# Attention prologue: second batch projected before the first scores, its scores placed between the first batch's transposes

### Which function is being tuned?

```python
attn = einsum('bqd,bkd->bqk', q, k) / sqrt(D)      # scores
attn = softmax(attn, axis=-1)
out  = einsum('bqk,bkd->bqd', attn, v) @ w_proj + b_proj
x = layernorm(x + out)                             # 16 x 512 x 128
x = layernorm(x + ffn(x))                          # gate, 8 experts, residual MLP
```

### What does the change do?

The second batch's low part is now subtracted on VectorE, its projection is issued ahead of the first scores into bank 7, and its `zH` and `zL` are made before the first exponentials and row maxima. Its twelve score matmuls are split by block and put between the transposes of the first batch, which fixes the first step by hand on TensorE and ScalarE. Six filler matmuls go away, and VectorE's split of the residual weights moves from the first step to the second.

```diff
--- before.py
+++ after.py
@@ -389,9 +389,10 @@
                 pe.matmul(psum[1][:, 0:1], w_raw[:, 1], b_q, start=True, stop=True).then_inc(prep_mm, 1)
                 keep_busy(6)
 
-                def scores(b, u):
-                    pe.wait_ge(zL_ready, b + 1)
-                    for j in range(J):
+                def scores(b, u, blocks):
+                    if blocks[0] == 0:
+                        pe.wait_ge(zL_ready, b + 1)
+                    for j in blocks:
                         wait(pe, prob_ready, J * (b - 1) + j + 1)
                         q = slice(j * P, (j + 1) * P)
                         pe.matmul(psum[j][:], zH[:, u, q], xtH[:, u], start=True, stop=False)
@@ -473,23 +474,23 @@
                 pe.matmul(psum[0][:], aH[:], xtL[:, 0], start=False, stop=True).then_inc(z_done, 1)
                 pe.wait_ge(vp_loaded, 16)
                 pe.matmul(psum[4][:, 0:D], w_raw[:, 2], w_raw[:, 3], start=True, stop=True).then_inc(prep_mm, 1)
+                pe.wait_ge(xtL_ready, 2)
+                pe.matmul(psum[7][:], aH[:], xtH[:, 1], start=True, stop=False)
+                pe.matmul(psum[7][:], aL[:], xtH[:, 1], start=False, stop=False)
+                pe.matmul(psum[7][:], aH[:], xtL[:, 1], start=False, stop=True).then_inc(z_done, 1)
                 pe.wait_ge(prep, 2)
                 pe.wait_ge(prep_g, 4)
                 pe.matmul(psum[5][:, 0:D], bv_b[:], w_raw[:, 3], start=True, stop=False)
                 pe.matmul(psum[5][:, 0:D], ones_row[0:1, :], bproj_row[:], start=False, stop=True).then_inc(prep_mm, 1)
-                keep_busy(6)
 
                 def step(i, u):
                     v = 1 - u
-                    if real(i):
-                        scores(i, u)
+                    if i > 1:
+                        scores(i, u, range(J))
                     if real(i - 1):
                         values(i - 1, v, range(J))
-                    if real(i + 1):
+                    if i > 0 and real(i + 1):
                         project(i + 1, v)
-                    if i == 0:
-                        pe.wait_ge(prep, 8)
-                        pe.wait_ge(consts_loaded, 16)
                     if i == 3:
                         pe.wait_ge(prep, 10)
                     if real(i - 3):
@@ -507,7 +508,17 @@
                     if real(i):
                         turn_probs(i, u, (2, 3))
 
-                schedule(pe, step)
+                scores(0, 0, range(J))
+                pe.wait_ge(prep, 8)
+                pe.wait_ge(consts_loaded, 16)
+                turn_probs(0, 0, (0, 1))
+                scores(1, 1, (0, 1))
+                turn_probs(0, 0, (2,))
+                scores(1, 1, (2,))
+                turn_probs(0, 0, (3,))
+                scores(1, 1, (3,))
+                for i in range(1, NB):
+                    step(i, i % 2)
                 values(NB - 1, 1, (0,))
                 rank(NB - 3, 1)
                 values(NB - 1, 1, (1, 2, 3))
@@ -550,7 +561,8 @@
                 def z_high(b, u):
                     act.wait_ge(z_done, b + 1)
                     wait(act, scores_done, J * (b - 1))
-                    act.activation(zH[:, u], psum[0][:], ACT.Identity, bias=c_z[:]).then_inc(zH_ready, 1)
+                    act.activation(zH[:, u], psum[7 if b == 1 else 0][:], ACT.Identity, bias=c_z[:])\
+                        .then_inc(zH_ready, 1)
 
                 def exps(b, u):
                     for j in range(J):
@@ -593,6 +605,13 @@
                 x_high(1, 1)
                 act.wait_ge(prep, 6)
                 z_high(0, 0)
+                z_high(1, 1)
+                exps(0, 0)
+                probT_copy(0, 0, 0)
+                probT_copy(0, 0, 1)
+                x_high(2, 0)
+                probT_copy(0, 0, 2)
+                probT_copy(0, 0, 3)
 
                 def step(i, u):
                     v = 1 - u
@@ -614,7 +633,8 @@
                         for j in range(J):
                             probT_copy(i, u, j)
 
-                schedule(act, step)
+                for i in range(1, NB):
+                    step(i, i % 2)
                 res_high(act, 0, 0)
                 normalise(NB - 2, 0)
                 gate_exp(NB - 3, 1)
@@ -654,12 +674,14 @@
                 ve.tensor_tensor(xtL[:, 0], xt_in[:, 0], xtH[:, 0].bitcast(F32), ALU.subtract).then_inc(xtL_ready, 1)
                 ve.wait_ge(prep_mm, 2)
                 ve.tensor_scalar(c_z[:], psum[1][:, 0:1], scale, None, ALU.mult).then_inc(prep, 1)
+                ve.wait_ge(xtH_ready, 2)
+                ve.tensor_tensor(xtL[:, 1], xt_in[:, 1], xtH[:, 1].bitcast(F32), ALU.subtract).then_inc(xtL_ready, 1)
                 ve.wait_ge(prep, 6)
 
                 def z_low(b, u):
                     ve.wait_ge(zH_ready, b + 1)
                     wait(ve, scores_done, J * (b - 1))
-                    ve.scalar_tensor_tensor(zL[:, u], psum[0][:], c_z[:], zH[:, u].bitcast(F32),
+                    ve.scalar_tensor_tensor(zL[:, u], psum[7 if b == 1 else 0][:], c_z[:], zH[:, u].bitcast(F32),
                                             ALU.add, ALU.subtract).then_inc(zL_ready, 1)
 
                 def row_max(b, u, j):
@@ -818,6 +840,7 @@
                 ve.wait_ge(prep_mm, 4)
                 ve.tensor_copy(w_vp[:], psum[4][:, 0:D]).then_inc(prep, 1)
                 ve.tensor_copy(b_vp[:], psum[5][:, 0:D]).then_inc(prep, 1)
+                z_low(1, 1)
 
                 def split_weights():
                     ve.wait_ge(consts_loaded, 16)
@@ -844,9 +867,9 @@
                     if real(i - 3):
                         gate_sums(i - 3, v)
                         slots_and_coefs(i - 3, v)
-                    if i == 0:
+                    if i == 1:
                         split_weights()
-                    if real(i + 1):
+                    if i > 0 and real(i + 1):
                         z_low(i + 1, v)
                     if real(i - 3):
                         slot_coef(i - 3, v)
@@ -912,8 +935,7 @@
                     po.tensor_tensor(coef_all[:, bass.ds(b, 1), :, 3], rs[:, u, 1], rs[:, u, 2], ALU.mult)\
                         .then_inc(s_ready, 1)
 
-                po.wait_ge(xtL_ready, 1)
-                x_low(1, 1)
+                po.wait_ge(xtL_ready, 2)
                 po.wait_ge(tok_loaded, 16)
                 po.tensor_copy(rows[:].rearrange("p b j d -> p (b j) d")[:, :, D:RW].bitcast(U32),
                                tok_t[:].rearrange("p (n a) -> p n a", a=1).broadcast_to([P, NB * J, RW - D]))\
```

### What did one profiled run look like?

How to read it: one execution, slowest core, us unless ns; L and a number is a source line. 1 busy time by engine, 2 the same in 40 slices (tenths; PEclk the granted TensorE clock), 3 DMA queues, 4 the chain that set the end, 5 groups by cost and what they waited for, 6 DMA issues and landing times. The chain is left out here.

```text
span 416.4 us, 8065 instructions
## 1 busy us (share of the span) xinstructions
PE 394.7 (95%) x2284; PEld 316.5 (76%) x2284; DVE 331.7 (80%) x1158; ACT 309.4 (74%) x634; POOL 281.3 (68%) x291
## 2 busy tenths in 40 slices
PE   8899999999999999987989999999999899999990
PEld 7567777767667777755888888888877689999990
DVE  4657898888888888876428999999996378898985
ACT  3878777787877777878748787887877887777760
POOL 4245677888888878775450466666757729999992
PEclk9999999999999999999899999999999999999996
DMA  8671244441121111400023232432211033334312
GB/s 242 245 259 52 78 172 172 178 166 67 43 63 56 33 34 32 133 6 8 7 81 105 86 108 53 132 115 86 65 39 45 14 127 101 103 106 142 110 52 76
DMA packets 27087, 39.49 MB, mean 95 GB/s; under 512 B 4718, under 2 KB 10861, under 8 KB 27042
## 3 DMA queue, kind: packets, MB, share of 16 engines
q1 hardware_dynamic: 22656, 34.71, 25.3%
q0 software_dynamic: 4096, 4.08, 3.4%
q10 hardware_dynamic: 290, 0.18, 0.2%
HBM read 22.16 MB, written 21.23 MB: 104 GB/s over the span
## 5 line engine op out<-in xcount | busy, mean ns | idle before, releaser
L1117 POOL DMA_INDIRECT moe_dram<-e_out,s_in x64 | 66.9, 1045 | 51.8 <-ACT e_out L1065 35.8
L236 POOL DMA_INDIRECT slots_dram<-rows,slot_all x64 | 63.3, 989 | 37.1 <-DVE slot_all L707 22.6
L180 PEld LDWEIGHTS bank<-res_out,h 128*128 128x128 f32 x480 | 61.6, 191 | 6.2 <-ACT bank L208 1.5
L180 PE MATMUL bank<-res_out,h 128*128 128x128 f32 x480 | 62.5, 275 | 1.1 <-ACT bank L208 1.1
L408 PE MATMUL bank<-probT,x_in 128*128 128x512 f32 x128 | 57.8, 593 | 0.8 <-issue 0.8
L561 ACT ACTIVATE prob<-bank,nmax 128x512 f32<-128x512 f32 x64 | 43.3, 686 | 19.9 <-DVE nmax L668 19.9
L169 ACT ACTIVATE h<-bank,vecs 128x512 f32<-128x512 f32 x64 | 43.1, 683 | 19.0 <-PE bank L164 18.8
L1054 ACT ACTIVATE h<-bank,vecs 128x512 f32<-128x512 f32 x64 | 43.9, 690 | 14.0 <-PE bank L1004 10.4
L1274 POOL TENSOR_SCALAR res<-y,mean,rs 128x128 f32<-128x128 f32 x56 | 48.1, 869 | 2.4 <-issue 2.0
L1158 DVE TENSOR_TENSOR hL<-h,hH 128x512 fp32r<-128x512 f32 x64 | 45.9, 717 | 2.2
L587 ACT ACTIVATE probT<-bank 128x512 f32<-128x512 f32 x64 | 35.9, 594 | 11.1 <-PE bank L448 10.8
(11 more groups left out here) (162 smaller groups left out, 1019.5 us busy)
## 6 DMA issues: line engine op xcount, KB each, us to landing
slots_dram<-empty_t SPq DMA_DIRECT2D x4, 1056.0 KB, 7.2
s_in<-slots_dram SPq DMA_DIRECT2D x16, 264.0 KB, 2.7
xt_in<-x_T SPq DMA_DIRECT2D x16, 256.0 KB, 3.4
x_in<-x_tok SPq DMA_DIRECT2D x16, 256.0 KB, 2.7
moe_dram<-zero_t SPq DMA_DIRECT2D x4, 1024.0 KB
moe<-moe_dram SPq DMA_DIRECT2D x16, 256.0 KB, 2.8
out<-res SPq DMA_DIRECT2D x14, 256.0 KB, 2.0
wi_in<-inter_w SPq DMA_DIRECT2D x8, 256.0 KB, 3.1
```

The source lines that it names most:

```text
L180: mm = pe.matmul(R, h2[:, u, c, j * P:(j + 1) * P], res_out[:, c], start=False, stop=(c == IC - 1), skip_group_check=True)
L236: po.indirect_dma_start(out=slots_dram, out_offset=bass.IndirectOffsetOnAxis(ap=slot_all[:, b, j:j + 1], axis=0), in_=rows[:, b, j], in_of ...
L1117: po.indirect_dma_start(out=moe_dram, out_offset=bass.IndirectOffsetOnAxis(ap=s_in[:, t % RING, j, D:D + 1].bitcast(U32), axis=0), in_=e_o ...
```

### How fast was the old version?

| What | Value |
|---|---|
| median of 3 runs (lowest, highest) | 418.33 us (417.09, 418.51) |
| profiled execution, device time | 418.19 us |
| profiled execution, span of the trace | 416.4 us |
| TensorE busy | 394.7 us, 95% |
| VectorE, ScalarE, GpSimd busy | 80%, 74%, 68% |
| first `xtL` subtraction on VectorE (L654), on GpSimd for the second batch (L891) | 0.69 us, 1.27 us |
| VectorE's first row maximum (L668) starts, and takes for four blocks | 9.10 us, 2.73 us |
| ScalarE's four exponentials of the first batch (L561) | 9.82 to 12.64 us |
| ScalarE's first copy to `probT` (L587) starts | 13.63 us |

### What happened to the run time?

About level: a run takes 0.42% less time than it did.

The changed kernel takes 416.51 us (median of 20 runs, 414.80 to 418.21) against 418.36 us (20 runs, 416.86 to 423.44) for the kernel before. The ratio is 0.9958, with a 95% interval from 0.9946 to 0.9970: a gain of about 1.8 us. The run of 423.44 us counts as slow and is left out of the ratio. The profiled execution is the longest of the changed kernel's runs: 418.21 us, with a span of 416.4 us, the same as that of before. So the two profiled spans alone show no gain, and the gain must be followed through the traces.

The account below looks back on a forecast made before the run. The prediction took TensorE to bound the attention. Filling its first-step holes, less the early projection's cost, was to gain 1.7 us, kept to the end: 418.33 - 1.7 = 416.6 us, 8 times in 10 between 415.4 and 418.0.

Parts of the forecast that it names:

- TensorE sets the pace: Attention: TensorE is busy 10.00 of 10 us in later steps, so the first step's 1.7 us gain is kept to the end.
- The early projection runs at the slow pitch of the start: First step: projection matmuls 0.43 us apart, about 1.3 us, from near 6.8 to near 8.1; first scores near 8.8 us.
- the wait for the second low part: Before the early projection: high part done at 6.05 us, VectorE's subtraction takes 0.69, so the projection starts near 6.8.
- The first product with the values at about 16.4 us: End of the first step: product at about 16.4 us instead of 18.09, a gain of 1.7 us.
- let the rest pack without a gap: After the first scores: scores until 11.6 us, two transposes, two score blocks, with banks freed by ScalarE's copies near 14.2.
- 416.6 us in all: Whole kernel: 418.33 less 1.7 gives 416.6 us, 8 times in 10 between 415.4 and 418.0.
- The danger: First scores without filler stay at 0.43 us pitch: twelve at 0.2 us more, 2.4 us, leaving about 419.0 us.

### Why was the prediction right, and which of its steps missed?

The main cause is shown. Before the change TensorE had a hole of 1.71 us between the transposes of the first step, and ahead of it the second batch's projection, 0.68 us behind the first scores. The change fills the hole with the second batch's scores and moves the projection ahead of the first scores, where it takes the place of six filler matmuls and of a wait of 0.41 us: the first scores begin at 8.12 us, against 8.10 before. From the first scores to the first product with the values the trace has 9.99 us before and 7.84 us after, 2.15 us less, and the kernel's time fell from 418.36 to 416.51 us. Neither part does it alone. With the early projection alone, and the second batch's scores in one group behind the transposes, the distance was 9.01 us and the kernel took 417.14 us. With the scores between the transposes but the projection in its old place it was 9.93 us, and the kernel took 418.66 us beside 418.47 for the kernel before. In that run TensorE waited 1.40 us for zL, so it is the early zL that lets the scores fill the hole.

- **TensorE sets the pace, so a hole filled at the start is kept to the end.** Right, where the clock is alike. The lead was 2.13 us at the first product with the values, 2.03 two steps later and 1.92 at the first matmul of the residual MLP. In the profiled execution it was then lost, because TensorE ran two stretches at a low granted clock instead of one (3.11 us against 1.12). With small filler matmuls put into TensorE's waits between attention and residual MLP, neither kernel's trace has such a stretch, and the kernel took 417.08 us without the change and 415.35 us with it.
- **The early projection runs at the slow pitch of the start, 0.43 us, and takes 1.3 us, so the first scores start near 8.8 us.** This step failed, in size. The projection ran at the fast pitch (0.34 us, then 0.23) and took 6.59 to 7.39, 0.8 us, and the scores began at 8.12. In the profile before, two pairs of 128-column matmuls that come next (6.23 and 6.45) already follow each other at the fast rate, 0.22 us; the prediction took its pitch from the two matmuls ahead of them. The first scores did begin at 8.88 in the profiled execution of the changed kernel with filler behind the attention, but because the second batch's input landed 0.78 us later, not by the pitch. The prediction counted the wait for the second low part, from a single landing of that input; that the landing can come later is a cost it did not price.
- **The first product with the values at about 16.4 us, a gain of 1.7 us.** It came at 15.96, a gain of 2.13. Two misses partly cancelled here. The scores began 0.68 us earlier than said, 0.5 us of it by the projection's pitch and 0.2 us because the second high part was done at 5.81 instead of 6.05. From there to the product the prediction had 7.6 us and the trace 7.84: it let the rest pack without a gap, but the product comes 0.48 us after the last score matmul instead of 0.23, just behind ScalarE's copy of the last transpose.
- **416.6 us in all.** Measured 416.51, ratio 0.9958 (0.9946 to 0.9970). That this fits better than the gain in the first step does is in part luck: 2.06 us lie between the lowest times (416.86 and 414.80), and the medians also carry the low-clock stretches between attention and experts, which the prediction had no term for. Late inputs may carry a part too; one trace shows one.
- **The danger, scores at the slow pitch for want of the filler.** It did not come. Without the six filler matmuls, in the run that had the projection in its old place, the first scores followed each other at 0.23 us after a wait of 0.50 us.

### What carries over to other kernels?

When an in-order engine has a hole that a later batch's work could fill, check first what that work needs: moving the scores alone only exchanged a wait for the copies (1.71 us) for a wait for zL (1.40 us), and pulling the projection forward alone left 1.26 us of the hole. Measure such a change between two events of the trace that enclose it (here from the first scores to the first product with the values), because the end of the span can hide it: here two profiled spans of 416.4 us each, with 2 us gained at the start of one. And when a stage is brought forward, look at which transfer it now stands behind.

### What did the runs show of the hardware that was not expected?

- TensorE's granted clock fell from the full 2.4 GHz to half (1.2 GHz; 0.50 in the rows of single microseconds) after short waits only. In the changed kernel's profile the waits from 180 us on were 0.79, 0.32, 0.25 and 0.55 us, with matmuls between them, and the clock fell at about 189.8 us; the same waits in the kernel before did not bring it down, and there it fell only after a further wait of 1.69 us, near 197.3 us. In all four traces without filler in these waits a low stretch followed that wait of 1.69 or 1.70 us; in two of them one had also followed the shorter waits. The low stretches lasted some 3 us each and cost 1.1 us in one execution and 3.1 us, for two, in the other. With filler in the five waits, which left at most 0.34 us of any, there was none in either trace, and nine of ten runs of the kernel before lay within 0.5 us of each other (the tenth took 418.46 us), where 26 of the 27 runs without filler spread over 416.8 to 418.8 us and one took 420.39 us. The Trainium skill, on its page "TensorE: Matmul & The Clock Gate", section "A second HAM failure mode: psum-queue depth-cycling", tells of frequent short idles between groups of matmuls that let the clock swing between its two levels; these traces agree, with waits of 0.25 to 1.70 us. Why the same waits bring it down in one execution and not in another stays open.
- The moment at which the pitch of the matmuls first rises to the fast one also moves from execution to execution: in the changed kernel's profile a 512-column matmul follows the last after 0.37 us at 5.31 us, while in the run that kept the projection in its old place two 128-column matmuls still took 0.42 us at 6.27 us. The slow pitch at the start, 0.43 us for 512 columns, is that of the later stretches at half clock, but the profile's rows give the granted clock as 1.00 in every microsecond there. So that the clock is the cause at the start is not shown, and at the start the pitch has to be read from the matmuls themselves.
